# Cross attention of a decoder layer: score products on 64-row halves, head scores spread out, one copy on another engine

## The chip, the cores and the metric

The kernel runs on one core of a Trainium2 chip. The metric is device time in microseconds of one execution; lower is better. Three executions of the kernel before took 945.18, 942.61 and 938.65 us, so its median is 942.61 us. One execution was profiled.

## The reference, cut to what matters

The layer works on 32 sequences of 64 rows and 256 columns: self attention over the 256 columns, cross attention with a context of the same shape, and a mixture of 16 experts, each followed by a layer norm. The change lies in the cross attention alone:

```python
x = _layernorm(x + _L0_attn_ref(x, Wq, Wk, Wv, Wo))
# cross attention: q is x, k and v are the context
qh = q.reshape(B, 8, 8, 256); kh = k.reshape(B, 8, 8, 256); vh = v.reshape(B, 8, 8, 256)
qk = einsum('bhdq,bhdl->bhql', qh, kh) * 8 ** -0.5        # 256 x 256 scores for each of 8 heads
sm = softmax(qk, axis=-1)
ret = einsum('bhql,bhdl->bhdq', sm, vh)
x = _layernorm(x + gamma * ret.reshape(B, 64, 256))
x = _layernorm(x + _L0_ffn_ref(x, ...))
```

A head has only 8 numbers per position, so the scores have a short contraction and a large output: 8 heads x 256 x 256 for each sequence.

## The kernel before, in words

The program has four stages, one behind the other: self attention with the turning of the expert weights, the cross attention, the routing and shared expert, the sparse experts. Each engine has its own instruction stream, written by hand in the order in which it runs; semaphores tie the streams together. Two sequences make a tile, so there are 16 tiles (`step2`), and the loop `for b in range(NB)` in a tile makes one **unit** of each sequence: 32 units. The tile loop is a hardware loop over three tiles at a time, four turns (`tiles3`), with the last four tiles written out.

Queries and keys lie in SBUF as bf16 in six products of three parts, so that the product is as exact as in f32: 48 rows (6 x 8) hold one head, and a pair of heads lies on the two 64-row halves of the 128 partitions. The query tensor `qs` has two planes; in plane r only half r holds numbers, the other half is zero. Three further rows hold the negative maximum of each query column in three bf16 parts, against rows of ones in the keys, so that a product gives score minus maximum directly (51 rows in all, `KM`).

In a unit u, TensorE does the following:

- **Head scores** (`head_scores`, L790): for one head, two matmuls of 256 columns into bank b1 or b2 (even or odd head). They are made two units ahead, for unit u+2, and the first two heads of unit u+3. VectorE takes each head's maximum (`head_max`, L1419) out of that bank. The scores of a head wait for the maximum of the head two before it, since it is in the same bank (`s_mx`).
- **Transposed scores** (`pair_scores_T`, L851): for a pair k of heads, two matmuls of 512 columns on all 128 rows into one of two double banks. ScalarE takes the exponential (`exps`, L1231) of 1024 columns into `prob2`. A pair waits for the exponential of the pair two before it (`s_ex`).
- **Turn of the maxima** (`turn_max2`, L835) for the next unit; ScalarE copies them (`rows`, L1224), and two DMAs put them into the query tensor. **Turn of the values** (`turn_values`, L842), once in a tile, at b = 0; VectorE copies them (`copy_values`, L1424).
- **Weighing** (`weigh2`, L863): four calls, (group 0, half 0), (0, 1), (1, 0), (1, 1). A call has four matmuls of 32 output rows, for four heads, which stand side by side in the array's columns; as they are f32, the trace shows eight records for a call. Group 0 waits for the exponentials of pairs 0 and 1, group 1 for those of pairs 2 and 3.
- **Turn of the sums** (`turn_sums`, L873): after the last weighing, ScalarE copies the sums out of bank b0 (L1245), and TensorE turns the copy back into b0. VectorE divides (`normalise`, L1429 and L1431).

VectorE's order in a unit is: maxima of heads 2 to 7 of unit u+2, maxima of heads 0 and 1 of unit u+3, `normalise` of unit u. ScalarE's order is: exponential of pair 1, `rows`, exponentials of pairs 2 and 3, copy of the sums, exponential of pair 0 of the next unit.

In the self attention two products have the same 64-row form that the change brings to the cross attention, in f32: L711 and L730 alternate between the two halves (b).

Of the kernel before, what the change touches and what calls it, by code (L numbers as in the profile page):

```python
# [30 lines left out]
P = 128  # L31
B, S, D = 32, 64, 256
# [40 lines left out]
def layer(nc, x, ctx, wq, wk, wv, wo, gamma, gate_w, w13, w2, sw13, sw2, out):  # L73
    stack = ExitStack()
    with stack:
# [57 lines left out]

        arena = mid("arena", [P, DC * MS * W2P])
        w2_in = arena[:, :].rearrange("p (c i) -> p c i", c=DC)
        prob2 = arena[:, 0:4 * 4 * D].rearrange("p (n c h q) -> p n c h q", n=4, h=2, c=DC)
        o_sb = [arena[:, 4096 + b * 1024:4096 + b * 1024 + 512] for b in range(NB)]
        rec2 = mid("rec2", [P, DC * H])
        qs = [mid(f"qs{p}", [P, 2, NB * NPAIR, D], BF16) for p in range(3)]
# [538 lines left out]
        def _(pe):  # L678
# [107 lines left out]
            def head_scores(u, t, b, h, p):  # L786
                pe.wait_ge(s_mx, H * u + h + 1)
                r, j = h % 2, b * NPAIR + h // 2
                for c in range(DC):
                    mm = pe.matmul(sS[h % 2][:, c * D:(c + 1) * D], qs[p][:, r, j, c * P:(c + 1) * P], ks[p][:, j, :],  # L790
                                   start=True, stop=True)
                mm.then_inc(s_sc, 1)
# [52 lines left out]
            def pair_scores_T(u, b, k, p):  # L845
                if k == 0:
                    pe.wait_ge(s_nr, 32 * (u + 1))
                pe.wait_ge(s_ex, NPAIR * u + k + 1)
                j = b * NPAIR + k
                for c in range(DC):  # L850
                    mm = pe.matmul(sT[k % 2][:, c * 2 * D:(c + 1) * 2 * D], ks[p][:, j, c * P:(c + 1) * P], qs[p][:, :, j, :],  # L851
                                   start=True, stop=True)
                mm.then_inc(s_tp, 1)

            def weigh2(u, b, g, c, p):

                if c == 0:
                    pe.wait_ge(s_ex, NPAIR * u + 2 * g + 4)
                    if g == 0:
                        pe.wait_ge(s_on, u + 1)  # L860
                for n in range(4):
                    h = 4 * g + n
                    mm = pe.matmul(b0[32 * n:32 * n + 32, g * D:(g + 1) * D], vs[p][:, c, b * H + h, :],  # L863
                                   prob2[:, h // 2, c, h % 2, :], start=(c == 0), stop=(c == DC - 1))
                if c == DC - 1:
                    mm.then_inc(s_pg, 1)

            def turn_sums(u, b):

                pe.wait_ge(s_o, u + 1)  # L870
                for c in range(DC):
                    for g in range(2):
                        mm = pe.transpose(b0[:, (c * 2 + g) * P:(c * 2 + g + 1) * P],  # L873
                                          o_sb[b][:, g * D + c * P:g * D + (c + 1) * P], ident[:, :])
                mm.then_inc(s_ot, 1)
# [11 lines left out]
            def prepare(t):  # L887
                pe.wait_ge(s_x2, t + 1)
                if t == 0:
                    pe.wait_ge(s_mx, H * B + 2)  # L890
                if t > HEAD:
                    pe.wait_ge(s_x2T, t)
                to = x2_bank(t)
                for c in range(DC):
                    mm = pe.transpose(to[:, c * P:(c + 1) * P], x1_all[:, t, c * P:(c + 1) * P], ident[:, :])
                mm.then_inc(s_x2p, 1)

            def step2(t, p, left, i):

                p1, p2 = (p + 1) % 3, (p + 2) % 3  # L900
                ending = isinstance(t, int) and t == T - 1
                for b in range(NB):
                    u = NB * t + b
                    following = left or b == 0

                    def ahead(*heads):
                        if left:
                            for h in heads:
                                head_scores(u + 2, t + 1, b, h, p1)

                    pair_scores_T(u, b, 1, p)
                    pair_scores_T(u, b, 2, p)
                    ahead(2, 3)
                    if following:
                        if b == 0 or left:
                            pe.wait_ge(s_v2, t + 1 + b)
                        turn_max2(u + 1)
                    if ending and b == 1:
                        turn_back(2)
                    pair_scores_T(u, b, 3, p)  # L920
                    if ending and b == 1:
                        prepare(0)
                    weigh2(u, b, 0, 0, p)
                    ahead(4, 5)
                    if left and b == 0:
                        pe.wait_ge(s_n2T, u + 2)
                        turn_values(t + 1, p1, i + (p + 1) // 3)
                    weigh2(u, b, 0, 1, p)
                    if ending:
                        turn_back((0, 3)[b])  # L930
                        if b == 1:
                            prepare(1)
                    weigh2(u, b, 1, 0, p)
                    ahead(6, 7)
                    weigh2(u, b, 1, 1, p)
                    if following:
                        pair_scores_T(u + 1, 1 - b, 0, p1 if b else p)
                    if ending:
                        if b == 0:
                            turn_back(1)  # L940
                        else:
                            prepare(2)
                    if left > b:
                        if b:
                            loaded2(p2, i + (p + 2) // 3)
                        for h in range(2):
                            head_scores(u + 3, t + 1 + b, 1 - b, h, p2 if b else p1)
                    turn_sums(u, b)

            turn_max2(0)  # L950
            pe.wait_ge(s_n2T, 1)
# [194 lines left out]
        def _(act):  # L1146
# [75 lines left out]
            def rows(u):  # L1222
                act.wait_ge(s_n2p, u + 2)
                act.copy(nrow2[:, :], b7b[0:2 * NPART * NPAIR, 512:512 + D]).then_inc(s_n2T, 1)  # L1224

            sT = (b34, b56)

            def exps(u, k):
                act.wait_ge(s_tp, NPAIR * u + k + 1)
                act.wait_ge(s_pg, 2 * u + k // 2 + 1)  # L1230
                act.activation(prob2[:, k, :, :, :].rearrange("p c h q -> p (c h q)"), sT[k % 2][:, :], ACT.Exp,  # L1231
                               scale=SCALE).then_inc(s_ex, 1)

            def step2(t, p, left, i):
                for b in range(NB):
                    u = NB * t + b
                    following = left or b == 0
                    exps(u, 1)
                    if following:
                        act.wait_ge(s_nr, 32 * (u + 1))  # L1240
                        rows(u + 1)
                    exps(u, 2)
                    exps(u, 3)
                    act.wait_ge(s_pg, 2 * u + 4)
                    act.copy(o_sb[b], b0[:, :]).then_inc(s_o, 1)  # L1245
                    if following:
                        exps(u + 1, 0)

            rows(0)
            exps(0, 0)  # L1250
            tiles3(act, step2)


# [97 lines left out]
        def _(dve):  # L1351
# [67 lines left out]
                dve.tensor_reduce(nmax2[b][:, :, h % 2, h // 2], sS[h % 2][:, :].rearrange("p (c f) -> p c f", c=DC), AX.X,  # L1419
                                  ALU.max, negate=True).then_inc(s_mx, 1)  # L1420

            def copy_values(t, p):
                dve.wait_ge(s_v2p, t + 1)
                dve.tensor_copy(vs[p][:, :, :, 0:HD], b7[:, 0:D].rearrange("p (c n d) -> p c n d", c=DC, d=HD)).then_inc(s_v2, 1)  # L1424

            def normalise(u, t, b):
                dve.wait_ge(s_ot, u + 1)
# [25 lines left out]
            def step2(t, p, left, i):  # L1453
                for b in range(NB):
                    if isinstance(t, int) and t == T - 1:
                        if b == 0:
                            dve.wait_ge(s_gam, 16)
                            norm2_sums(0)
                            norm2_sums(1)
                        else:  # L1460
                            norm2_scale(0)
                            norm2_sums(2)
                            norm2_scale(1)
                            norm2_sums(3)
                            norm2_scale(2)
                    u = NB * t + b
                    if left:
                        for h in range(2, H):
                            head_max(u + 2, b, h)
                            if h == 5 and b == 0:  # L1470
                                copy_values(t + 1, (p + 1) % 3)
                    if left > b:
                        for h in range(2):
                            head_max(u + 3, 1 - b, h)
                    normalise(u, t, b)

            for b in range(NB):
                for h in range(H):
                    head_max(b, b, h)
            copy_values(0, 0)  # L1480
            for h in range(2):
                head_max(2, 0, h)
            tiles3(dve, step2)
# [280 lines left out]
```

## Time and profile before

| | us |
|---|---|
| median of three executions (938.65 to 945.18) | 942.61 |
| the profiled execution | 938.93 |
| its span, first to last instruction | 937.2 |
| mean granted TensorE clock | 0.967 |
| cross attention, from the first copy of the sums (L1245) at 228.34 to the last at 445.27 | 216.93 |

The profile shows one execution. Busy time is the time in which an engine has an instruction in flight; matmuls overlap their neighbours, so a matmul's record (0.27 us for 256 columns in bf16) is much longer than the distance to the next one (0.11 us). How long a block of matmuls holds TensorE is therefore read from the start of the block to the start of the next block. In the timeline, records of one line that follow each other are merged, and "x4" is their number; a bracket tells how long the engine had been idle and who ended it. L numbers are lines of the kernel before, unless said otherwise. PE is TensorE, DVE is VectorE, ACT is ScalarE.

### The profile page before, as it was taken

What the parts mean: (1) busy time and instruction counts of PE and PEld (TensorE: products, weight loads), DVE (VectorE), ACT (ScalarE), POOL (GpSimd) and SP (SyncE); (2) the same over time, 40 slices, a digit from 0 to 9 for tenths busy, and PEclk for the clock granted to TensorE, in tenths of its full rate; (3) what the DMA queues carried; (4) which work ended last, traced back from release to release, by engine and by line L of the source; (5) the groups of instructions that cost most, each with busy time, mean ns of one, the idle gap of its engine ahead of it and who ended that gap; (6) DMA issues with size and microseconds to landing.
All of it is one profiled execution on the core that took longest, in us unless ns stands there. A gap on an engine that the chain in (4) does not pass through costs nothing.

```text
span 937.2 us, 18444 instructions
## 1 busy us (share of the span) xinstructions
PE 865.8 (92%) x5206; PEld 566.8 (60%) x5207; DVE 501.8 (54%) x1271; ACT 378.9 (40%) x761; POOL 251.7 (27%) x482
## 2 busy tenths in 40 slices
PE   4599999988999999999899997999999999999986
PEld 2367677664444444444677774767677676777764
DVE  6166666646888888886675232322222222247573
ACT  1133333345666677666223232233333333322221
POOL 3034334311111111111227774000000000077772
PEclk8699999979999999999799998999999999999999
DMA  4666667671432432420002222133333333233331
GB/s 113 154 152 147 163 151 160 153 177 37 93 86 52 91 84 54 92 48 3 1 7 102 96 101 84 46 102 93 99 99 95 95 101 90 78 105 96 108 107 40
DMA packets 94483, 88.01 MB, mean 94 GB/s; under 512 B 12700, under 2 KB 83052, under 8 KB 94444
## 3 DMA queue, kind: packets, MB, share of 16 engines
q1 hardware_dynamic: 60512, 48.00, 21.1%
q10 hardware_dynamic: 27596, 22.21, 8.4%
q0 software_dynamic: 6336, 17.31, 5.9%
q8 instruction: 21, 0.34, 0.2%
q14 instruction: 18, 0.15, 0.1%
HBM read 51.04 MB, written 36.04 MB: 93 GB/s over the span
## 4 chain that ended last, share of the span: by engine, by line
PE 71%; POOL 11%; issue 6%; DVE 6%; ACT 2%; ACTq 2%; DMA 1%; SPq 0%; POOLq 0%; DVEq 0%
PE bank L1073 10%; PE bank L1088 7%; PE bank L863 7%; POOL spare L635 6%; PE bank L851 6%; PE bank L790 6%; PE bank L996 6%; POOL back L646 4%; PE bank L741 3%; PE bank L694 3%; PE bank L1067 3%; PE bank L1013 2%; PE bank L730 2%; PE bank L748 2%; PE bank L1080 2%
## 5 line engine op out<-in xcount | busy, mean ns | idle before, releaser
L1419 DVE TENSOR_REDUCE nmax<-bank 128x2 f32<-128x512 f32 x256 | 164.0, 685 | 49.7 <-PE bank L790 47.7
L996 PE MATMUL bank<-w13T,aT_all 128*128 128x352 f32 x448 | 155.7, 471 | 0.0
L1231 ACT ACTIVATE arena<-bank 128x1024 f32<-128x1024 f32 x128 | 126.8, 1015 | 12.9 <-PE bank L851 12.8
L646 POOL DMA_INDIRECT back<-y_rows,slot_i x66 | 67.2, 1018 | 237.8 <-DMA y_rows<-yg 219.0
L1073 PE MATMUL bank<-w13T,xgT 128*128 x324 | 111.1, 465 | 0.1
L996 PEld LDWEIGHTS bank<-w13T,aT_all 128*128 128x128 f32 x448 | 81.2, 194 | 27.4 <-issue 1.9
L1265 ACT ACTIVATE dsilu<-bank 128x176 f32<-128x176 f32 x112 | 35.6, 318 | 151.3 <-PE bank L996 151.3
L1088 PE MATMUL bank<-w2T,hidT 128*128 x324 | 83.2, 379 | 0.6 <-ACT hidT L1304 0.6
L790 PE MATMUL bank<-ks,qs 128*128 128x256 bf16 x512 | 79.6, 276 | 1.5 <-DVE nmax L1419 0.8
L863 PE MATMUL bank<-arena,vs 128*32 128x256 f32 x1024 | 77.9, 389 | 0.1
L851 PE MATMUL bank<-qs,ks 128*128 128x512 bf16 x256 | 74.2, 388 | 4.2 <-DMA qs<-nrow 2.5
L1684 DVE TENSOR_TENSOR hid<-bank,silu 128x176 f32<-128x176 f32 x81 | 27.7, 342 | 92.1 <-ACT silu L1300 92.1
L1088 PEld LDWEIGHTS bank<-w2T,hidT 128*128 128x128 f32 x324 | 61.5, 190 | 22.0 <-issue 1.0
L1591 DVE SCALAR_TENSOR_TENSOR dhid<-bank,comb,dsilu 128x176 f32<-128x176 f32 (+2 forms) x120 | 36.7, 334 | 67.2 <-ACT dsilu L1265 66.7
L635 POOL DMA_INDIRECT spare<-x_all,slot_i x66 | 64.4, 976 | 28.3 <-issue 19.2
L790 PEld LDWEIGHTS bank<-ks,qs 128*128 128x128 bf16 x512 | 41.8, 98 | 49.6 <-DVE nmax L1419 28.5
L1680 DVE COPY xgT<-bank 128x256 f32<-128x256 f32 x81 | 34.3, 425 | 62.0 <-PE bank L1067 62.0
L1073 PEld LDWEIGHTS bank<-w13T,xgT 128*128 128x128 f32 x324 | 55.0, 190 | 18.1 <-issue 0.3
L1300 ACT ACTIVATE silu<-bank 128x176 f32<-128x176 f32 x81 | 25.7, 318 | 93.5 <-PE bank L1073 93.5
L1013 PE MATMUL bank<-w2T,dhidT 128*128 128x256 f32 x224 | 58.3, 383 | 1.6 <-ACT dhidT L1269 1.2
L581 POOL CAST nparts<-nmax 128x16 bf16<-128x16 f32 x32 | 6.3, 197 | 197.0 <-DVE nmax L1419 192.9
L1013 PEld LDWEIGHTS bank<-w2T,dhidT 128*128 128x128 f32 x224 | 42.3, 192 | 17.2 <-ACT dhidT L1269 2.5
(179 smaller groups left out, 1275.3 us busy)
## 6 DMA issues: line engine op xcount, KB each, us to landing
xg<-spare SPq DMA_DIRECT2D x81, 128.0 KB, 2.2
y_rows<-yg ACTq DMA_DIRECT2D x81, 128.0 KB, 1.8
spare<-w2T SPq DMA_DIRECT2D x64, 128.0 KB, 2.3
qs<-spare SPq DMA_DIRECT2D x32, 256.0 KB, 4.3
spare<-w2T SPq DMA_DIRECT2D x64, 96.0 KB, 3.7
ks<-spare SPq DMA_DIRECT2D x32, 192.0 KB, 3.4
aT_all<-in_L_ffn_w ACTq DMA_DIRECT2D x16, 352.0 KB
w2T<-in_ctx SPq DMA_DIRECT2D x32, 64.0 KB, 3.2
```

The lines of the kernel that those rows point to most:

```text
L635: pool.indirect_dma_start(out=x_rows[:, :], out_offset=bass.IndirectOffsetOnAxis(ap=slot_i[:, n:n + 1], axis=0), in_=x1_all[:, t, :], in_o ...
L646: pool.indirect_dma_start(out=back[t % 3][:, k, :], out_offset=None, in_=y_rows[:, :], in_offset=bass.IndirectOffsetOnAxis(ap=slot_i[:, n: ...
L790: mm = pe.matmul(sS[h % 2][:, c * D:(c + 1) * D], qs[p][:, r, j, c * P:(c + 1) * P], ks[p][:, j, :], start=True, stop=True)
L851: mm = pe.matmul(sT[k % 2][:, c * 2 * D:(c + 1) * 2 * D], ks[p][:, j, c * P:(c + 1) * P], qs[p][:, :, j, :], start=True, stop=True)
L863: mm = pe.matmul(b0[32 * n:32 * n + 32, g * D:(g + 1) * D], vs[p][:, c, b * H + h, :], prob2[:, h // 2, c, h % 2, :], start=(c == 0), stop ...
L996: mm = pe.matmul(bUp[n % 3], aT_all[:, t, c, :], w13T[:, 2 * m + h, c, :], start=(c == 0), stop=(c == DC - 1))
L1013: pe.matmul(bY, dhidT[:, h, :], w2T[:, 4 * m + 2 * h, :], start=(begin and h == 0), stop=False)
L1073: mm = pe.matmul(eG[p % 2], xgT[p % 3][:, c, :], w13T[:, :, :, :].rearrange("p e c g -> p (e c g)")[:, bass.ds(at + c * G, G)], start=(c = ...
L1088: mm = pe.matmul(eY[p % 2], hidT[p % 3][:, k, :], w2T[:, :, :].rearrange("p e d -> p (e d)")[:, bass.ds(at + k * D, D)], start=(k == 0), s ...
L1231: act.activation(prob2[:, k, :, :, :].rearrange("p c h q -> p (c h q)"), sT[k % 2][:, :], ACT.Exp, scale=SCALE).then_inc(s_ex, 1)
L1419: dve.tensor_reduce(nmax2[b][:, :, h % 2, h // 2], sS[h % 2][:, :].rearrange("p (c f) -> p c f", c=DC), AX.X, ALU.max, negate=True).then_i ...
L1591: ins = dve.scalar_tensor_tensor(out=to, in0=others, scalar=comb[:, t - TS, 2 * m + h:2 * m + h + 1], in1=gated, op0=ALU.mult, op1=ALU.mult)
```

## The change

Four edits, all in the cross attention; instructions of other stages stay.

1. A pair's transposed scores are four matmuls of 256 columns in place of two of 512. Each reads only the 51 rows of one half, and neighbours alternate between the halves. The two halves write to different banks (head first, then column half), so `prob2` and the exponential have their axes in that order.
2. The head scores of heads 2 to 7 of the unit ahead are issued one head at a time, between the other pieces; before, they came in pairs. Head 4 now stands ahead of the first weighing, head 6 between the second and the third.
3. Of the two heads of unit u+3, head 0 stays ahead of the turn of the sums, and head 1 goes behind it.
4. The copy of the values goes from VectorE to ScalarE, behind the exponential of pair 3.

```diff
-        prob2 = arena[:, 0:4 * 4 * D].rearrange("p (n c h q) -> p n c h q", n=4, h=2, c=DC)
+        prob2 = arena[:, 0:4 * 4 * D].rearrange("p (n h c q) -> p n h c q", n=4, h=2, c=DC)
...
                 for c in range(DC):
-                    mm = pe.matmul(sT[k % 2][:, c * 2 * D:(c + 1) * 2 * D], ks[p][:, j, c * P:(c + 1) * P], qs[p][:, :, j, :],
-                                   start=True, stop=True)
+                    for r in range(2):
+                        at, rows = (r * DC + c) * D, slice(HALF * r, HALF * r + KM)
+                        mm = pe.matmul(sT[k % 2][:, at:at + D], ks[p][rows, j, c * P:(c + 1) * P], qs[p][rows, r, j, :],
+                                       start=True, stop=True)
                 mm.then_inc(s_tp, 1)
...
                     pair_scores_T(u, b, 1, p)
+                    ahead(2)
                     pair_scores_T(u, b, 2, p)
-                    ahead(2, 3)
+                    ahead(3)
...
                     pair_scores_T(u, b, 3, p)
...
+                    ahead(4)
                     weigh2(u, b, 0, 0, p)
-                    ahead(4, 5)
+                    ahead(5)
...
+                    ahead(6)
                     weigh2(u, b, 1, 0, p)
-                    ahead(6, 7)
+                    ahead(7)
                     weigh2(u, b, 1, 1, p)
...
-                        for h in range(2):
-                            head_scores(u + 3, t + 1 + b, 1 - b, h, p2 if b else p1)
+                        head_scores(u + 3, t + 1 + b, 1 - b, 0, p2 if b else p1)
                     turn_sums(u, b)
+                    if left > b:
+                        head_scores(u + 3, t + 1 + b, 1 - b, 1, p2 if b else p1)
...
+            def copy_values(t, p):
+                act.wait_ge(s_v2p, t + 1)
+                act.copy(vs[p][:, :, :, 0:HD], b7[:, 0:D].rearrange("p (c n d) -> p c n d", c=DC, d=HD)).then_inc(s_v2, 1)
...
                     exps(u, 2)
                     exps(u, 3)
+                    if left and b == 0:
+                        copy_values(t + 1, (p + 1) % 3)
                     act.wait_ge(s_pg, 2 * u + 4)
                     act.copy(o_sb[b], b0[:, :]).then_inc(s_o, 1)
```

Two places on TensorE show what moves. The first is the turn from one unit to the next, from the last weighing (L863, L865 after the change) over the transposed scores of the next unit's pair 0 (L851, L853 after) and head scores (L790) to the turn of the sums (L873, L875 after). Before:

```order
L863 MATMUL bank<-arena,vs 32x256 x4
L847 REGISTER_ALU
L848 REGISTER_ALU
L851 MATMUL bank<-qs,ks 128x512 x2
L787 ISA
L790 MATMUL bank<-ks,qs 128x256 x2
L787 REGISTER_ALU
L790 MATMUL bank<-ks,qs 128x256 x2
L873 MATMUL bank<-ident,arena 128x128 x4
```

With the change:

```order
L865 MATMUL bank<-arena,vs 32x256 x4
L847 REGISTER_ALU
L848 REGISTER_ALU
L853 MATMUL bank<-qs,ks 128x256 x4
L787 ISA
L790 MATMUL bank<-ks,qs 128x256 x2
L875 MATMUL bank<-ident,arena 128x128 x4
L787 REGISTER_ALU
L790 MATMUL bank<-ks,qs 128x256 x2
```

The head scores of head 1 moved from ahead of the turn of the sums to behind it, and the transposed scores became four matmuls.

The second place is from the transposed scores of pair 3 (L851, L853 after) to the third weighing, in a unit with b = 0, where the values are turned (L842). Before:

```order
L851 MATMUL bank<-qs,ks 128x512 x2
L863 MATMUL bank<-arena,vs 32x256 x4
L787 REGISTER_ALU
L790 MATMUL bank<-ks,qs 128x256 x2
L787 REGISTER_ALU
L790 MATMUL bank<-ks,qs 128x256 x2
L842 MATMUL bank<-ident,c_in 128x128 x2
L863 MATMUL bank<-arena,vs 32x256 x4
L858 REGISTER_ALU
L863 MATMUL bank<-arena,vs 32x256 x4
```

With the change:

```order
L853 MATMUL bank<-qs,ks 128x256 x4
L787 REGISTER_ALU
L790 MATMUL bank<-ks,qs 128x256 x2
L865 MATMUL bank<-arena,vs 32x256 x4
L787 REGISTER_ALU
L790 MATMUL bank<-ks,qs 128x256 x2
L842 MATMUL bank<-ident,c_in 128x128 x2
L865 MATMUL bank<-arena,vs 32x256 x4
L787 REGISTER_ALU
L790 MATMUL bank<-ks,qs 128x256 x2
L860 REGISTER_ALU
L865 MATMUL bank<-arena,vs 32x256 x4
```

Head 4 moved ahead of the first weighing, head 5 stays behind it, and head 6 stands between the second and the third.

## Rows read from the trace of the kernel before

**Rows 1.** One stretch (--windows): length; busy us of PE, PEld, DVE, ACT, POOL; clock; DMA.
```profile
223.40:438.95 215.55, 213.97 (x1926) 96.32 (x1925) 171.71 (x316) 146.73 (x185) 25.02 (x120) 1.00 0.29 66
```

**Rows 2.** Timeline of ACT (start, us, line, operation, idle before): copies of the sums bound units.
```profile
334.24 0.59 ACT L1245 COPY arena<-bank 128x512 f32<-128x512 f32 x1 [1.87 <-PE bank L863]
...
341.35 0.59 ACT L1245 COPY arena<-bank 128x512 f32<-128x512 f32 x1 [1.96 <-PE bank L863]
...
344.58 1.92 ACT L1231 ACTIVATE arena<-bank 128x1024 f32<-128x1024 f32 x2
348.36 0.59 ACT L1245 COPY arena<-bank 128x512 f32<-128x512 f32 x1 [1.87 <-PE bank L863]
```

**Rows 3.** Timeline of PE in the unit with b = 1 between those copies.
```profile
340.44 0.27 PE L790 MATMUL bank<-ks,qs 128*128 128x256 bf16 x1
340.64 0.64 PE L863 MATMUL bank<-arena,vs 128*32 128x256 f32 x8
341.21 0.61 PE L851 MATMUL bank<-qs,ks 128*128 128x512 bf16 x2
341.66 0.62 PE L790 MATMUL bank<-ks,qs 128*128 128x256 bf16 x4
342.11 0.60 PE L873 MATMUL bank<-ident,arena 128*128 128x128 f32 x4
342.55 1.08 PE L851 MATMUL bank<-qs,ks 128*128 128x512 bf16 x4
...
344.79 0.64 PE L863 MATMUL bank<-arena,vs 128*32 128x256 f32 x8
...
347.12 0.61 PE L790 MATMUL bank<-ks,qs 128*128 128x256 bf16 x4
347.66 0.64 PE L863 MATMUL bank<-arena,vs 128*32 128x256 f32 x8
348.23 0.60 PE L851 MATMUL bank<-qs,ks 128*128 128x512 bf16 x2
```

**Rows 4.** Timeline of PE in the unit before it, b = 0: the turn of the values.
```profile
338.79 0.38 PE L842 MATMUL bank<-ident,c_in 128*128 128x128 f32 x2
339.10 1.07 PE L863 MATMUL bank<-arena,vs 128*32 128x256 f32 x16
```

**Rows 5.** Timeline of DVE over the same unit and a turn of the hardware loop.
```profile
342.18 1.29 DVE L1419 TENSOR_REDUCE nmax<-bank 128x2 f32<-128x512 f32 x2 [0.36 <-PE bank L790]
343.38 0.25 DVE L1429 RECIPROCAL rec<-bank 128x16 f32<-128x16 f32 x1
...
344.01 1.26 DVE L1419 TENSOR_REDUCE nmax<-bank 128x2 f32<-128x512 f32 x2
...
347.55 1.29 DVE L1419 TENSOR_REDUCE nmax<-bank 128x2 f32<-128x512 f32 x2 [0.46 <-PE bank L790]
...
350.40 0.25 DVE L1429 RECIPROCAL rec<-bank 128x16 f32<-128x16 f32 x1
...
351.33 1.29 DVE L1419 TENSOR_REDUCE nmax<-bank 128x2 f32<-128x512 f32 x2
```

**Rows 6.** Timeline of PE in the self attention: products on alternating 64-row halves, f32.
```profile
109.47 1.03 PE L711 MATMUL bank<-w2T 64*128 64x256 f32 x8
110.44 0.52 PE L758 MATMUL bank<-ident,aT_all 88*128 88x88 f32 x4
```

**Rows 7.** Timeline of PE in the shared expert: 256 columns f32, 128 rows.
```profile
469.97 1.03 PE L1013 MATMUL bank<-w2T,dhidT 128*128 128x256 f32 x4
470.84 0.60 PE L1015 MATMUL bank<-w2T,dhidT 112*128 112x256 f32 x2
```

**Rows 8.** Timelines of ACT and PE: a turn of sums that waits for its copy.
```profile
432.90 0.59 ACT L1245 COPY arena<-bank 128x512 f32<-128x512 f32 x1 [1.87 <-PE bank L863]
...
433.54 0.66 PE L873 MATMUL bank<-ident,arena 128*128 128x128 f32 x4 [0.17 <-ACT arena L1245]
```

**Rows 9.** One line's instructions on ACT: duration ns min/median/max of a 256-column copy.
```profile
L1256 ACT COPY aT_all<-bank x12: 372/372/373, 456.2 to 549.2; 128x256 f32<-128x256 f32 x12
```

More of the change, by code:

```diff
@@ L863, in weigh2 @@
                     mm = pe.matmul(b0[32 * n:32 * n + 32, g * D:(g + 1) * D], vs[p][:, c, b * H + h, :],
-                                   prob2[:, h // 2, c, h % 2, :], start=(c == 0), stop=(c == DC - 1))
+                                   prob2[:, h // 2, h % 2, c, :], start=(c == 0), stop=(c == DC - 1))
                 if c == DC - 1:
@@ L1230, in exps @@
                 act.wait_ge(s_pg, 2 * u + k // 2 + 1)
-                act.activation(prob2[:, k, :, :, :].rearrange("p c h q -> p (c h q)"), sT[k % 2][:, :], ACT.Exp,
+                act.activation(prob2[:, k, :, :, :].rearrange("p h c q -> p (h c q)"), sT[k % 2][:, :], ACT.Exp,
                                scale=SCALE).then_inc(s_ex, 1)
@@ L1249, in _ @@
             rows(0)
+            copy_values(0, 0)
             exps(0, 0)
@@ L1420, in head_max @@
                                   ALU.max, negate=True).then_inc(s_mx, 1)
-            def copy_values(t, p):
-                dve.wait_ge(s_v2p, t + 1)
-                dve.tensor_copy(vs[p][:, :, :, 0:HD], b7[:, 0:D].rearrange("p (c n d) -> p c n d", c=DC, d=HD)).then_inc(s_v2, 1)
             def normalise(u, t, b):
@@ L1469, in step2 @@
                             head_max(u + 2, b, h)
-                            if h == 5 and b == 0:
-                                copy_values(t + 1, (p + 1) % 3)
                     if left > b:
@@ L1479, in _ @@
                     head_max(b, b, h)
-            copy_values(0, 0)
             for h in range(2):
```

## The prediction

> **What bounds the kernel now.** All edits lie in the cross attention, so I read that stage: the busy times of the stretch first, then the copies of the sums that mark the units, then the timelines of the three engines inside one unit. In the stretch of 215.55 us, PE is busy for 213.97, DVE for 171.71, ACT for 146.73, at full clock [rows 1]. A busy PE is not yet the bound, since its records overlap; what counts is who ends the last wait in a unit. From copy of the sums to copy of the sums a unit takes 348.36 - 341.35 = 7.01 us with b = 1, and 341.35 - 334.24 = 7.11 with b = 0, where the values are turned as well [rows 2]. All steady units alternate so.
>
> In PE's timeline the blocks follow each other almost without a gap [rows 3]. The unit prices, from block start to block start, are:
>
> - two heads' scores (four matmuls) followed by a block of the same 128-row form: 342.11 - 341.66 = 0.45, so 0.11 for a matmul of 256 columns;
> - a pair's transposed scores: 341.66 - 341.21 = 0.45, twice 512 columns;
> - two heads followed by a weighing, which uses the array as four 32-column parts: 347.66 - 347.12 = 0.54. The 0.09 more is the price of a switch of form: the last matmul starts at 340.44, the weighing at 340.64, 0.20 later, of which 0.11 are its columns;
> - a weighing with the switch behind it: 348.23 - 347.66 = 0.57, so 0.47 and 0.10;
> - the turn of the sums: 342.55 - 342.11 = 0.44.
>
> ACT stands idle for 1.87 us ahead of each copy of the sums [rows 2], so it has room.
>
> **Edit 1, the halves.** The trace has no bf16 product on alternating halves, but the same form in f32. Eight records of L711 take 110.44 - 109.47 = 0.97 us with a switch behind, 0.11 a record [rows 6]. Four f32 records of 256 columns on 128 rows take 470.84 - 469.97 = 0.87, 0.22 each [rows 7]. So two halves run at once in f32. Bounds for a block of four bf16 matmuls: 0.23 us if the halves run together (half of 0.45), 0.45 if one after the other. I take 0.23, the row with the same shape. That saves 4 x 0.22 = 0.88 us of PE a unit.
>
> The price is the form. The head scores next to these blocks stay on 128 rows. I count the borders between unlike forms in the order of a unit: 8 before, 16 with the change. Going into and out of pairs 1 and 2 gives four, out of pair 3 one, around head 6 between two weighings two, out of pair 0 one. At 0.10 each, 0.80 us. So PE's own work falls by 0.08 us a unit, almost nothing.
>
> The Trainium skill (TensorEngine Tiling (Array Packing), Key Properties) says that a change of tiling mode drains TensorE. Taken as a wait for the recorded end of the last matmul (0.27 us long), a switch would cost 0.27 - 0.11 = 0.16 and not 0.09; the trace shows 0.20 from start to start, not 0.27 [rows 3]. The sum by that rule is the second rival below.
>
> **Edits 2 and 3, the order.** Here a new chain of waits closes, and it decides. Head 4's scores need the bank that the maximum of head 2 frees. VectorE takes, in this order, heads 0 and 1, the normalisation, head 2. Before, head 4 came behind the first weighing, so PE had other work while VectorE got there. Now head 4 stands ahead of all four weighings, and head 1, from which VectorE goes on, is behind the turn of the sums, which waits for ACT's copy. Everything behind head 4 on PE (four weighings, heads 5 to 7, the turn of the values) waits with it, and through the last weighing ACT's next copy. Going round, from the start of the copy of the sums:
>
> 1. copy start to turn of the sums, when that waits: 433.54 - 432.90 = 0.64 [rows 8]. It will wait: from the last weighing's start PE needs 0.57 + 0.23 + 0.09 + 0.23 = 1.12 to arrive there (weighing, pair 0, switch, head 0), and the copy allows it after 0.70 + 0.64 = 1.34 (0.70 in step 8), so it waits 0.22.
> 2. turn of the sums: 0.44 [rows 3].
> 3. head 1, from its start to the start of its maximum: 347.55 - 347.12 = 0.43 [rows 3, 5].
> 4. maximum of head 1: half of 343.38 - 342.18, 0.60 [rows 5].
> 5. normalisation, to the next maximum: 344.01 - 343.38 = 0.63 [rows 5].
> 6. maximum of head 2 to its end, 1.29 - 0.60 = 0.69, and 0.05 to PE as in step 1 (0.64 less the copy's 0.59): 0.74. Sum so far 3.48.
> 7. head 4 with a switch, 0.54 - 0.22 = 0.32; the first weighing starts at 3.80. Before, it started at 344.79 - 341.35 = 3.44 [rows 2, 3].
> 8. three times a weighing and one head, each with its switch: 3 x (0.57 + 0.32) = 2.67, and from the last weighing's start to the copy 348.36 - 347.66 = 0.70 [rows 2, 3]. ACT is in time for it: the third weighing starts at 3.80 + 1.78 = 5.58, and the exponentials that it needs ended at 346.50 - 341.35 = 5.15 before (344.58 + 1.92) [rows 2].
>
> Together 7.17 us with b = 1. With b = 0 the turn of the values adds 339.10 - 338.79 = 0.31 less the switch of 0.09 [rows 4]: 7.39. Against 7.01 and 7.11 that is 0.16 and 0.28 more. There is no transposed score in this ring: what edit 1 makes faster or slower lies beside it, under the two waits. Between the turn of the sums and head 4 PE has 2.6 us of its own to do (0.66 for the turn and head 1, three pairs at 0.23, heads 2 and 3 at 0.23, the turn of the maxima at about 0.12, an estimate from half the columns, and seven switches at 0.10), and the ring takes 0.44 + 0.43 + 0.60 + 0.63 + 0.74 = 2.84. The slack is 0.2.
>
> Units 1 to 29 close this ring: 15 with b = 1, 14 with b = 0. 15 x 0.16 + 14 x 0.28 = 6.3 us. Where the hardware loop turns, VectorE takes 351.33 - 350.40 = 0.93 in place of 0.63 for step 5 [rows 5]; before, that lay under the first weighing, now it is in the ring: four times 0.30, 1.2 us (nothing, if PE were late there). Sum: 7.5 us slower.
>
> **Edit 4, the copy of the values.** On ACT a copy of this size takes 0.37 us [rows 9], behind the exponential of pair 3, which ended at 346.50; the copy of the sums came at 348.36 [rows 2]. So 1.87 us of idle time cover it. Without that cover it would cost 16 x 0.37 = 6 us. On VectorE it sat between heads 5 and 6, outside the ring: nothing gained. The turn of the maxima that waits for it comes a unit later.
>
> **The sum.** 938.93 us of the profiled execution + 7.5 = 946.4. The median of the three runs, 942.61, lies 3.7 above that execution; on it the forecast is 950.1, 0.8% slower. A measurement of this kernel can tell about 1% from no change, so 952.0 and 933.2 are the limits.
>
> **The rivals.**
>
> - The halves don't run at once in bf16, so the change doesn't do what it says. A block costs 0.45, three of them lie between the turn of the sums and head 4: 3 x 0.22 = 0.66, less the slack of 0.2, 0.46 a unit (pair 0's 0.22 fits its own wait). 29 x 0.46 = 13.3 more: 963. For it: no bf16 row. Against: L711 has the same halves, banks and order. It decides once a block costs more than 0.30. Chance 0.11.
> - A switch into or out of the 64-row form costs 0.16. Six of them lie in that stretch: 6 x 0.07 = 0.42, less 0.2, 0.22 a unit, 6.4 more: 956.5. For it: only the self attention's borders show this form; against: L711's 0.97 leaves 0.09 for it [rows 6]. Chance 0.13. The Trainium skill's rule of the drain, quoted above, is this case.
> - The leg over VectorE does not hold up head 4 (its wait of 0.2 vanishes), and only the copy of the sums holds up the turn. Then 6.97 and 7.19: 15 x -0.04 + 14 x 0.08 = 0.5, no loop turn: 943. Against: the maxima, 0.60 each, stand in fixed order. Chance 0.10.
> - Neither wait binds and PE's stream sets the pace: another 0.22 less, 6.75 and 6.97. 15 x -0.26 - 14 x 0.14 = -5.9: 937. This is not slower, and needs ACT's copy and VectorE both to be early. Chance 0.06.
>
> **The numbers.** The forecast has 0.60, and by the scatter of the runs shown (3.3 us each way) its own range is 946.5 to 953.5. Leaving out the first rival and the last leaves 0.83; the range takes in the second and third with a margin, 941.5 to 957.5. Slower by over 1%: 0.11, most of 0.13, and a fifth of 0.60, together 0.34. Faster by over 1%: 0.03, half of the last rival by scatter. Within 1%: 0.63.
>
> **What would show it.** Units of about 7.2 and 7.4 us between copies of the sums; head 4 idle ahead of its weight load until a maximum, about 0.2 us in each unit, and the turn of the sums idle until the copy, about 0.2; the first weighing 3.8 us behind the copy; blocks of 64-row products about 0.33 from start to start with their switch. Units below 7.0 would refute the ring; blocks of 0.5 would bring the first rival.

## The result, and the profile after

The change takes 948.7 us, the median of 20 runs (939.72 to 955.15), where the kernel before takes 940.5 in 20 runs. The ratio is 1.0067, with a 95% interval from 1.0037 to 1.0097: slower by 0.7%, about 6.3 us. The ratio is one of mean times; it leaves out one run of the kernel before that took 2946.69 us, and the change's two longest runs, the profiled one among them, while the two medians lie 8.2 us apart. The forecast was 950.1 us.

The profile below is of an execution that took 955.10 us, with a span of 953.2. A second execution ("The change again", below) shows that what makes this one longer lies outside the cross attention.

The first view is the timeline of ACT after the change: the copies of the sums, whose distance is the unit (start us, duration, line, operation, idle before).

```profile
330.81 0.59 ACT L1257 COPY arena<-bank 128x512 f32<-128x512 f32 x1 [1.96 <-PE bank L865]
...
338.36 0.59 ACT L1257 COPY arena<-bank 128x512 f32<-128x512 f32 x1 [2.01 <-PE bank L865]
...
345.56 0.59 ACT L1257 COPY arena<-bank 128x512 f32<-128x512 f32 x1 [1.96 <-PE bank L865]
...
353.00 0.59 ACT L1257 COPY arena<-bank 128x512 f32<-128x512 f32 x1 [1.93 <-PE bank L865]
...
360.21 0.59 ACT L1257 COPY arena<-bank 128x512 f32<-128x512 f32 x1 [1.97 <-PE bank L865]
...
367.98 0.59 ACT L1257 COPY arena<-bank 128x512 f32<-128x512 f32 x1 [2.01 <-PE bank L865]
```

A unit with b = 1 takes 360.21 - 353.00 = 7.21 us, where it took 7.01 [rows 2]. With b = 0 there are three lengths here in place of one of 7.11: 353.00 - 345.56 = 7.44, 338.36 - 330.81 = 7.55 and 367.98 - 360.21 = 7.77. From the first copy to the last, all 32 of them, the stretch grows from 216.93 to 225.54 us: 8.61 more.

The next view is PE's timeline in the unit with b = 1 that answers to [rows 3].

```profile
353.19 0.39 PE L790 MATMUL bank<-ks,qs 128*128 128x256 bf16 x2
353.64 0.66 PE L875 MATMUL bank<-ident,arena 128*128 128x128 f32 x4
354.13 0.38 PE L790 MATMUL bank<-ks,qs 128*128 128x256 bf16 x2
354.44 0.39 PE L853 MATMUL bank<-qs,ks 51*128 51x256 bf16 x4
354.77 0.39 PE L790 MATMUL bank<-ks,qs 128*128 128x256 bf16 x2
...
355.95 0.39 PE L853 MATMUL bank<-qs,ks 51*128 51x256 bf16 x4
356.50 0.39 PE L790 MATMUL bank<-ks,qs 128*128 128x256 bf16 x2 [0.15 <-DVE nmax L1432]
356.82 0.64 PE L865 MATMUL bank<-arena,vs 128*32 128x256 f32 x8
...
359.50 0.64 PE L865 MATMUL bank<-arena,vs 128*32 128x256 f32 x8
```

A block of transposed scores with its border takes 354.77 - 354.44 = 0.33 (L853). Pair 3, the block at 355.95, would let head 4 start at 355.95 + 0.33 = 356.28. It starts at 356.50, with the maximum named as its releaser: 0.22 of waiting. The turn of the sums (L875) would be free to start 0.23 behind head 0, at 353.42. It starts at 353.64, again 0.22 later and 0.64 behind the copy. These are the two waits of the forecast's ring.

The busy time by engine over 27 units shows it as a mean: length, then busy us of PE, PEld, DVE, ACT and POOL, granted clock, share and rate of DMA.

```profile
242.00:441.00 199.00, 192.70 (x1918) 72.67 (x1918) 154.97 (x270) 131.47 (x177) 22.53 (x108) 1.00 0.31 69
```

PE is busy for 96.8% of this stretch, at full clock, where it was 99.3% [rows 1]. What was added to the units is in part idle time of PE: 6.3 us here, where the stretch before had 1.6.

### The profile page after: what moved, and what is told of

It reads as the page before. It is cut to its first block, busy times and chain, and to the rows that moved or that the text cites. A ratio compares the mean times of both kernels' runs of the same rounds, so it can differ in the third digit from the quotient of the medians.

```text
span 953.2 us, 18956 instructions
## 1 busy us (share of the span) xinstructions
PE 877.3 (92%) x5462; PEld 558.4 (59%) x5463; DVE 501.9 (53%) x1255; ACT 381.3 (40%) x777; POOL 251.0 (26%) x482
## 4 chain that ended last, share of the span: by engine, by line
PE 65%; POOL 11%; DVE 9%; issue 7%; ACT 3%; ACTq 2%; DMA 1%; DVEq 0%; SPq 0%; POOLq 0%
PE bank L1079 10%; PE bank L865 8%; PE bank L1094 7%; POOL spare L635 6%; PE bank L1002 6%; PE bank L790 6%; DVE nmax L1432 4%; POOL back L646 4%; PE bank L741 3%; PE bank L694 3%; PE bank L1073 3%; PE bank L875 2%; PE bank L1019 2%; PE bank L748 2%; PE bank L730 2%
## 5 line engine op out<-in xcount | busy, mean ns | idle before, releaser
L1432 DVE TENSOR_REDUCE nmax<-bank 128x2 f32<-128x512 f32 x256 | 169.7, 686 | 60.2 <-PE bank L790 56.5
L790 PE MATMUL bank<-ks,qs 128*128 128x256 bf16 x512 | 100.7, 280 | 7.1 <-DVE nmax L1432 4.0
L865 PE MATMUL bank<-arena,vs 128*32 128x256 f32 x1024 | 81.2, 392 | 0.3 <-ACT arena L1241 0.3
L790 PEld LDWEIGHTS bank<-ks,qs 128*128 128x128 bf16 x512 | 32.0, 97 | 75.4 <-DVE nmax L1432 41.5
L853 PE MATMUL bank<-qs,ks 51*128 51x256 bf16 x512 | 50.9, 278 | 3.7 <-DMA qs<-nrow 2.5
```

The lines of the kernel that those rows point to most:

```text
L853: mm = pe.matmul(sT[k % 2][:, at:at + D], ks[p][rows, j, c * P:(c + 1) * P], qs[p][rows, r, j, :], start=True, stop=True)
```

## The experiments

The units below are the usual distances between copies of the sums on ACT, within 0.01; longer ones at some places of the loop come later. "Stretch" is from the first of these copies to the last.

| kernel | unit b = 1 | unit b = 0 | stretch | whole time |
|---|---|---|---|---|
| before | 7.01 | 7.11 | 216.93 | 940.5 (20 runs) |
| the change | 7.21 | 7.43 | 225.54 | 948.7 (20 runs) |
| order alone (edits 2 to 4) | 7.21 | 7.50 | 226.63 | 947.99 (1 run) |
| halves alone (edit 1) | 6.81 | 6.81 | 210.50 | 931.62 (6 runs) |
| both links undone | 6.74 | 6.97 | 211.89 | 931.34 (9 runs) |
| head 4 back alone | 6.95 | 7.19 | 218.22 | 933.78 (1 run) |
| head 1 back alone | 6.98 | 7.20 | 218.35 | 937.87 (1 run) |
| the copy alone (edit 4) | 7.02 | 7.11 | 216.97 | 945.05 (1 run) |
| the change again | 7.21 | 7.43 | 225.56 | 946.99 (1 run) |
| halves not alternating | 7.21 | 7.43 | 225.53 | 950.55 (1 run) |

Single whole times scatter by several us, so what separates the kernels with one run each is the stretch and the unit. The ratios below are to runs of the kernel before that were taken beside the experiments (median 939.62 us, 16 runs).

**The order alone.** The change with the transposed scores as before, on 128 rows:

```
 for c in range(DC):
-    for r in range(2): ... qs[p][rows, r, j, :]
+    mm = pe.matmul(sT[k % 2][:, c*2*D:(c+1)*2*D], ks[p][:, j, c*P:(c+1)*P], qs[p][:, :, j, :], ...)
```

> The change with its transposed scores put back to two matmuls of 512 columns on 128 rows (edits 2 to 4 alone). The ring (turn of the sums, head 1, VectorE's two maxima and normalisation, head 4, four weighings, copy of the sums) holds no transposed score, so its units should stay at 7.2 us (b = 1) and 7.4 us (b = 0), within 0.05, and the stretch from the first copy of the sums to the last at 225 us, 8 over the kernel before. The rival that puts the loss on the 64-row form (borders between unlike forms, slow blocks) expects the loss to go with the form: units of 7.0 and 7.1 us, 217 us.

ACT's copies of the sums in this kernel:

```profile
324.91 0.58 ACT L1255 COPY arena<-bank 128x512 f32<-128x512 f32 x1 [1.96 <-PE bank L863]
...
332.46 0.58 ACT L1255 COPY arena<-bank 128x512 f32<-128x512 f32 x1 [2.02 <-PE bank L863]
...
339.67 0.58 ACT L1255 COPY arena<-bank 128x512 f32<-128x512 f32 x1 [1.96 <-PE bank L863]
```

The unit with b = 1 is 339.67 - 332.46 = 7.21 us, the same as in the change, though each of its four blocks of scores takes the longer form. So the loss needs no 64-row product; the order makes it. With this order the halves are worth 1.1 us over the whole stretch.

The equal length doesn't show VectorE's leg of the ring, though. Here are pair 3 and head 4 of the same unit, first in the timeline of TensorE's weight loads (PEld), then in PE's:

```profile
335.51 0.11 PEld L851 LDWEIGHTS bank<-qs,ks 128*128 128x128 bf16 x2 [0.21 <-ACT arena L1239]
```

```profile
335.52 0.60 PE L851 MATMUL bank<-qs,ks 128*128 128x512 bf16 x2
335.96 0.39 PE L790 MATMUL bank<-ks,qs 128*128 128x256 bf16 x2
```

Head 4 starts 335.96 - 332.46 = 3.50 behind the copy, as in the change. But it starts 0.44 behind pair 3, which is the price of that block alone (0.45 in [rows 3]), so it doesn't wait; pair 3 is what was held up, by ScalarE's exponential of pair 1. In the four tiles that are written out, VectorE's normalisation takes 0.10 less and the change's units with b = 1 fall to 7.10, while this kernel's stay at 7.20 (406.26 to 413.46). So two chains reach head 4 together here, and that both give 7.21 is luck. The expectation missed with b = 0: 7.50 in place of 7.4, and 226.6 us in place of 225 for the stretch. There pair 3 is held up until 342.81 - 339.67 = 3.14 behind the copy, where it is 335.52 - 332.46 = 3.06 with b = 1, so transposed scores do stand on the path of this kernel.

**The halves alone.** The kernel before with edit 1 and nothing else:

```
 for c in range(DC):
-    mm = pe.matmul(sT[k % 2][:, c*2*D:(c+1)*2*D], ks[p][:, j, c*P:(c+1)*P], qs[p][:, :, j, :], ...)
+    for r in range(2):
+        mm = pe.matmul(sT[k % 2][:, at:at + D], ks[p][rows, j, c*P:(c+1)*P], qs[p][rows, r, j, :], ...)
```

> The kernel before with edit 1 alone: four matmuls on alternating halves, old order, copy on VectorE. The ring theory: head 4 is again behind the first weighing, so nothing of the ring is left; TensorE saves 4 x 0.22 us of streaming and pays three borders more (11 for 8, 0.10 each), 0.58 us a unit, of which only what today's waits leave is gained: units of about 6.9 us, the stretch of copies 3 us under the 216.9 of before. The form rival: a block and its borders cost what they save or more, units of 7.0 to 7.2 us.

The ratio to the kernel before is 0.990 (0.9861 to 0.994). The stretch is 6.4 us shorter, twice what was expected. ACT's timeline over one of its units with b = 1:

```profile
337.64 0.59 ACT L1247 COPY arena<-bank 128x512 f32<-128x512 f32 x1 [1.87 <-PE bank L865]
338.13 1.03 ACT L1233 ACTIVATE arena<-bank 128x1024 f32<-128x1024 f32 x1
339.37 1.02 ACT L1233 ACTIVATE arena<-bank 128x1024 f32<-128x1024 f32 x1 [0.21 <-PE bank L853]
...
340.67 1.92 ACT L1233 ACTIVATE arena<-bank 128x1024 f32<-128x1024 f32 x2
344.45 0.58 ACT L1247 COPY arena<-bank 128x512 f32<-128x512 f32 x1 [1.87 <-PE bank L865]
```

And the weight load of the third weighing, in PEld's timeline of the same unit:

```profile
342.63 0.16 PEld L865 LDWEIGHTS bank<-arena,vs 128*32 128x32 f32 x8 [0.59 <-ACT arena L1233]
```

The same weight load in the kernel before, in the unit of [rows 3]:

```profile
346.54 0.16 PEld L863 LDWEIGHTS bank<-arena,vs 128*32 128x32 f32 x8 [0.48 <-ACT arena L1231]
```

In both kernels the third weighing waits for the exponentials of the last two pairs, which end here at 340.67 + 1.92 = 342.59. So with the old order and b = 1 it is the run of exponentials that sets the unit. They end 342.59 - 337.64 = 4.95 us behind the copy of the sums, against 5.15 in the kernel before [rows 2], and from there to the next copy both take 1.86. The gain of 0.20 a unit lies in how early the scores reach ScalarE, and the halves deliver them earlier: the last two exponentials start 340.67 - 337.64 = 3.03 behind the copy, where it was 3.23 [rows 2]. With b = 0 the unit falls by 0.30, from 7.11 to 6.81: there pair 3 starts 2.88 behind the copy in place of 2.99, and the first weighing 3.21 in place of 3.52.

**Both links undone.** The change with head 4 back behind the first weighing and head 1 back ahead of the turn of the sums, its halves and the other single heads kept:

```
-ahead(4)
 weigh2(u, b, 0, 0, p)
-ahead(5)
+ahead(4, 5)
...
-head_scores(u + 3, t + 1 + b, 1 - b, 0, p2 if b else p1)
+for h in range(2):
+    head_scores(u + 3, t + 1 + b, 1 - b, h, p2 if b else p1)
 turn_sums(u, b)
-if left > b:
-    head_scores(u + 3, t + 1 + b, 1 - b, 1, p2 if b else p1)
```

> The change with two moves undone: head 4 behind the first weighing, head 1 ahead of the turn of the sums; halves, the other single heads and the copy on ScalarE stay. The ring theory: both links are open, units of 6.75 us (b = 1) and 6.95 us (b = 0), 31 units about 5 us under before and 13 under the change; some 0.5% faster than before. The form rival: all the borders but one pair are still there, so units stay at 7.1 us or more.

ACT's copies of the sums:

```profile
327.50 0.58 ACT L1255 COPY arena<-bank 128x512 f32<-128x512 f32 x1 [1.74 <-PE bank L865]
...
334.24 0.58 ACT L1255 COPY arena<-bank 128x512 f32<-128x512 f32 x1 [1.71 <-PE bank L865]
...
341.21 0.58 ACT L1255 COPY arena<-bank 128x512 f32<-128x512 f32 x1 [1.69 <-PE bank L865]
```

The units are 6.74 and 6.97, the figures that the prediction's fourth rival worked out for PE's own stream. They still hold small waits: with b = 1 head 6 starts 346.03 - 345.40 = 0.63 behind the second weighing, where a weighing with its switch takes 0.57 [rows 3], and with b = 0 pair 3 starts 0.08 later than with b = 1, behind ScalarE's exponential. Where the hardware loop turns, its units are still longer, 355.19 - 347.95 = 7.24 in place of 6.97: there the maximum of head 3 comes late and head 5 waits for it, so heads 4 and 5 take 352.39 - 351.67 = 0.72 in place of 0.45 [rows 3]. The stretch is 13.65 us shorter than the change's and 5.0 shorter than before. The ratio to before is 0.9899 (0.9862 to 0.9936), about 6 to 13 us; what lies beyond the 5.0 is outside this stretch and was not followed. This version and the one with the halves alone both beat the two given kernels, and can't be told apart by their whole times.

**Each link by itself.** In the next two kernels one of the two hunks just shown is applied to the change: head 4 back, then head 1 back.

> The change with head 4 alone put back behind the first weighing. The ring over VectorE is opened; the wait of the turn of the sums for ScalarE's copy stays, since head 1 is still behind it. TensorE then goes from the turn of the sums (0.64 behind the copy) through 2.63 us of its own to the first weighing and on to the copy: 0.64 + 2.63 + 4 weighings, heads 4 to 7 and their borders = 6.9 us with b = 1, 7.1 with b = 0. If it is head 1 alone that matters, units stay at 7.2 and 7.4.

ACT's copies with head 4 back:

```profile
319.44 0.59 ACT L1256 COPY arena<-bank 128x512 f32<-128x512 f32 x1 [1.71 <-PE bank L865]
...
326.68 0.59 ACT L1256 COPY arena<-bank 128x512 f32<-128x512 f32 x1 [1.75 <-PE bank L865]
```

This is a unit with b = 0 of 7.24 us at the place in the loop where the change has 7.55. With b = 1 the unit falls from 7.21 to 6.95.

> The change with head 1 alone put back ahead of the turn of the sums; head 4 stays ahead of the first weighing. VectorE goes from head 0 straight to head 1 without waiting for the turn: head 4 may start 0.72 + 0.60 + 0.60 + 0.63 + 0.74 = 3.29 us behind the copy in place of 3.48, so units lose 0.19: 7.02 us with b = 1 and 7.24 with b = 0. If head 1 has no part in the loss, units stay at 7.2 and 7.4; if it is all of it, they fall to 6.75.

ACT's copies with head 1 back:

```profile
323.23 0.58 ACT L1256 COPY arena<-bank 128x512 f32<-128x512 f32 x1 [1.95 <-PE bank L865]
...
330.54 0.58 ACT L1256 COPY arena<-bank 128x512 f32<-128x512 f32 x1 [2.02 <-PE bank L865]
```

The same place takes 7.31, and the unit with b = 1 falls to 6.98. So the two links take 0.26 and 0.23 off the unit by themselves, and 0.47 together: nearly additive, and each near one wait of 0.22. The match is not exact in its parts, as head 4 back also saves a border of 0.09 and leaves head 6 a wait of 0.04. With head 4 back the turn of the sums still waits for its copy, and with head 1 back head 4 still waits for the maximum.

**The copy alone.** The kernel before with the copy of the values moved from VectorE to ScalarE:

```
+def copy_values(t, p):
+    act.wait_ge(s_v2p, t + 1)
+    act.copy(vs[p][:, :, :, 0:HD], b7[:, 0:D]...).then_inc(s_v2, 1)
...
     exps(u, 3)
+    if left and b == 0:
+        copy_values(t + 1, (p + 1) % 3)
```

> The kernel before with edit 4 alone: the values copied by ScalarE behind the exponential of pair 3. Idle time of ScalarE covers it and VectorE's copy was on no path: units of 7.01 and 7.10 us as before, the stretch of copies at 216.9 within 0.5. A rival in which the copy delays ScalarE's copy of the sums would add 0.37 us to every unit with b = 0, 6 us in the stretch.

ACT's copies of the sums:

```profile
324.69 0.59 ACT L1251 COPY arena<-bank 128x512 f32<-128x512 f32 x1 [1.87 <-PE bank L863]
...
331.80 0.59 ACT L1251 COPY arena<-bank 128x512 f32<-128x512 f32 x1 [1.70 <-PE bank L863]
```

The unit with b = 0 is 7.11, as before, though ScalarE's idle time ahead of its second copy fell from 1.96 [rows 2] to 1.70. The stretch is 216.97 against 216.93: the edit costs nothing and gains nothing.

**The change again.** The same kernel a second time, for the time that lies outside the stretch.

> The change once more, for a second profile. Ring theory: units again 7.21 and 7.43 us (7.8 where the loop turns), within 0.02, and a stretch of copies of 225.5 us within 0.5, whatever the whole time is: where the whole time differs from the first profile, the difference lies ahead of or behind the cross attention. If the scatter of the whole time came out of this stretch, its length would differ by some us.

The span is 945.0 against 953.2, and the stretch 225.56 against 225.54. Of the 8.1 us between the executions, 5.3 lie ahead of the first copy of the sums (234.52 against 229.19) and 2.8 behind the last. Here are the same 46 us of the self attention in both executions (columns as in the view by engine above), first of the change as profiled above:

```profile
14.00:60.00 46.00, 31.44 (x144) 21.57 (x145) 14.30 (x36) 8.00 (x16) 4.08 (x8) 0.67 0.54 127
```

and of its second execution:

```profile
14.00:60.00 46.00, 30.39 (x160) 19.94 (x162) 16.53 (x41) 9.06 (x18) 4.87 (x10) 0.74 0.60 143
```

The granted clock is 0.67 in the first and 0.74 in the second, because the stretch at 1.2 GHz that begins near 29 us lasts 20.5 us there and 13.7 here. Another one, near 190 us, lasts 17.1 and 13.7. PE was busy for about 31 of the 46 us in both, so these rows don't say why one was granted less. The same program shows both, so this is no part of the change.

**The halves not alternating.** The change with the two halves in blocks instead of in turn:

```
-for c in range(DC):
-    for r in range(2):
+for r in range(2):
+    for c in range(DC):
```

> The change with the four matmuls of a pair in the order half 0, half 0, half 1, half 1 in place of alternating. If halves run at once because neighbours lie on different halves, only the second and third matmul now overlap: a block takes three times 0.11 in place of two, 0.33 us plus its border, 0.43 from start to start in place of 0.33. Three blocks between the turn of the sums and head 4 add 0.33, of which the slack of 0.2 takes up most: units of 7.3 and 7.5 us, 0.1 longer than with the change. If the order of the halves is indifferent, blocks stay at 0.33 and units at 7.2 and 7.4.

PE's timeline:

```profile
358.01 0.38 PE L790 MATMUL bank<-ks,qs 128*128 128x256 bf16 x2
358.32 0.39 PE L853 MATMUL bank<-qs,ks 51*128 51x256 bf16 x4
358.65 0.39 PE L790 MATMUL bank<-ks,qs 128*128 128x256 bf16 x2
```

Here the expectation missed. The block still takes 358.65 - 358.32 = 0.33 with its border, and the stretch is 225.53. The four records start at 358.324, 358.330, 358.443 and 358.449, two by two, as in the change, where the two of a pair lie 3 ns apart instead of 6. So the overlap doesn't need neighbours in the program to lie on different halves. The records don't tell which matmul is which; whether the halves start out of program order stays open. The Trainium skill (TensorE: Matmul & The Clock Gate, Part 3) states that matmuls start in program order. Were that so here, the second product, on the same half as the first, would have started 0.11 behind it, the time that its columns take in [rows 3]; the trace has 6 ns.

## Why the prediction came out as it did

**The ring, confirmed.** Its steps, from the copy at 353.00: the turn of the sums after 0.64 (forecast 0.64), the start of head 4 after 356.50 - 353.00 = 3.50 (3.48), the first weighing after 3.82 (3.80), the last weighing 359.50 - 356.82 = 2.68 later (2.67), and the next copy 360.21 - 359.50 = 0.71 behind it (0.70). One term was mis-sized: the turn of the sums takes 354.13 - 353.64 = 0.49 and not 0.44 [rows 3]; in this unit, where the turn waits, the second of its four matmuls starts 0.165 behind the first and the others 0.11 apart. The remaining differences are of 0.01 to 0.02. The unit came to 7.21 where 7.17 was forecast, and 7.43 where it was 7.39. Undoing the two links, one by one and together, removed the waits of 0.22, which shows the mechanism of the change and not only the size. With the order alone, the same length has in part another cause, as its trace shows.

**The loop, mis-sized and partly missed.** The forecast had four turns of the hardware loop at 0.30, 1.2 us. VectorE's normalisation shows what there is. The rows are pairs, the reciprocal and the next maximum, in VectorE's timeline of the change:

```profile
243.89 0.25 DVE L1439 RECIPROCAL rec<-bank 128x16 f32<-128x16 f32 x1
...
244.92 1.86 DVE L1432 TENSOR_REDUCE nmax<-bank 128x2 f32<-128x512 f32 x3
...
332.97 0.25 DVE L1439 RECIPROCAL rec<-bank 128x16 f32<-128x16 f32 x1
...
333.71 1.86 DVE L1432 TENSOR_REDUCE nmax<-bank 128x2 f32<-128x512 f32 x3
...
355.16 0.25 DVE L1439 RECIPROCAL rec<-bank 128x16 f32<-128x16 f32 x1
...
355.78 1.86 DVE L1432 TENSOR_REDUCE nmax<-bank 128x2 f32<-128x512 f32 x3
...
362.37 0.25 DVE L1439 RECIPROCAL rec<-bank 128x16 f32<-128x16 f32 x1
...
363.30 1.29 DVE L1432 TENSOR_REDUCE nmax<-bank 128x2 f32<-128x512 f32 x2 [0.15 <-issue]
...
414.17 0.25 DVE L1439 RECIPROCAL rec<-bank 128x16 f32<-128x16 f32 x1
...
414.69 1.85 DVE L1432 TENSOR_REDUCE nmax<-bank 128x2 f32<-128x512 f32 x3
```

The usual step is 0.62 (355.16 to 355.78), as forecast. It is 0.93 at a turn of the loop (362.37). There are three such turns, not four, and their units are 7.80, 7.78 and 7.77, longer by 0.34 to 0.37 than 7.43. It is 1.03 at 243.89, in the loop's first pass, two units behind the loop's beginning, and 0.74 at 332.97, the same place in a later pass. The units there are 7.84 once and 7.55 three times, 0.41 and 0.12 longer. In the last tiles, which are written out, the step is 0.52, and the units fall by 0.11, to 7.10 and 7.32. So each length of a unit in the change follows from this one step in the ring, within 0.03. What it costs beyond the usual unit sums to 1.06 + 0.41 + 0.36 = 1.83 us, and the last five units give 0.5 back. That the 1.3 left over lies near the forecast's 1.2 is luck: one turn too many was counted, and neither the place in the loop body nor the gain behind the loop was foreseen. In the kernel before, its units with b = 0 stay within 7.02 to 7.14: there the same step lay beside other work. That cover is thin. In the faster kernels the three turns still cost 0.27 to 0.31 (both links undone) and 0.19 to 0.23 (halves alone) over their usual units, so opening the links doesn't hide VectorE's long step. Why the first pass is slower at that place was not followed.

**The sum.** The stretch lost 8.61 us where 7.5 was forecast. Of this, 12 units with b = 1 give 12 x 0.195 = 2.34; the four long units, over those at the same places before, 2.72; the three of 7.55, 1.33; the other five with b = 0 in the loop 1.65; and the rest, behind the loop, 0.57. The whole-time ratio, 3.5 to 9.1 us, holds both the forecast and the measured stretch.

**Edit 1.** The block of 0.33 with its border was right. The borders into and out of the 64-row form cost 0.09: a head from 354.13 to 354.44 takes 0.31, of which two matmuls are 0.22. That is the price of [rows 3], and the second rival, with 0.16, falls. The rule it came from, that a change of tiling mode drains TensorE (the Trainium skill, TensorEngine Tiling (Array Packing), Key Properties), didn't show here as a wait for the recorded end of the matmul. The first rival, with blocks of 0.5, falls as well. "Almost nothing" for PE's own work was counted for the new order alone. With the old order edit 1 takes 6.4 us off the stretch, which the prediction had not seen. It took ScalarE's idle time ahead of each copy for room, and never asked whether the exponentials ended the last wait of a unit in the kernel before; by the weight load at 346.54 they did with b = 1. It also put every transposed score beside the ring, with a slack of 0.2; on 128 rows, in the order alone, that slack is used up. The gain of edit 1 and the loss of the order are not independent: 9.7 us lost by the order alone, 6.4 gained by the halves alone, and 8.6 lost by both.

**Edit 4.** It cost nothing and gained nothing, as forecast.

**The third and fourth rivals.** They were right about the sizes and wrong about the condition. Without VectorE's leg the unit is 6.95 and 7.19 (forecast 6.97 and 7.19), without either wait 6.74 and 6.97, small waits of 0.06 to 0.08 included that the rivals didn't have; but in the change both waits bind.

## What to carry to other kernels

When work is reordered in front of an engine that looks saturated, walk the whole ring of waits with its start-to-start times, from one copy around to the next: a block moved ahead of its usual cover can turn another engine's small fixed steps into the pace of the loop, as it did here. An improvement and a reordering that come in one change should be timed apart, since here the first alone is worth 1% and the second hid it. Steps on a side engine that cost next to nothing under cover, as here those at a turn of the hardware loop (0.3 us on VectorE), come in at full price once they stand in the ring. And two versions of a loop that take the same time may be held by different waits, so the length of a unit alone doesn't tell the cause.

## What the runs showed of the hardware

- Four bf16 products on two 64-row halves take the same 0.33 us with their border whichever way the halves alternate in the program, with starts in pairs 3 or 6 ns apart.
- The same VectorE step, a reciprocal and a multiplication up to the next operation, took 0.52 us in written-out code, 0.62 in the loop, 0.74 or 1.03 at one place of the loop body and 0.93 at the loop's turn.
- The same program was granted the lower clock, 1.2 GHz, for 20.5 us of its self attention in one execution and for 13.7 in another; in the first, the first copy of the sums came 5.3 us later.
